# ScalarE's mask of a step, ahead of or behind the normalisation of a row

**Trace summary.** How to read it: one execution, slowest core, us unless ns; L and a number is a source line. 1 busy time by engine, 2 the same in 40 slices (tenths; PEclk the granted TensorE clock), 3 DMA queues, 4 the chain that set the end, 5 groups by cost and what they waited for, 6 DMA issues and landing times.

```text
span 1027.6 us, 22454 instructions
## 1 busy us (share of the span) xinstructions
PE 884.7 (86%) x7316; PEld 748.6 (73%) x7316; DVE 783.6 (76%) x2014; ACT 520.4 (51%) x775; POOL 162.1 (16%) x582
## 2 busy tenths in 40 slices
PE   6598898798798888898888988889988889888997
PEld 4387787687687777687777777768777777777776
DVE  4877777777787777677777877777877777888882
ACT  5554455455555545554554554555455455454431
POOL 0001111111111111111111111111111111111111
PEclk9689998999999999899899999989998999999999
DMA  9898777877777878758777778776788687698411
GB/s 322 122 265 187 212 195 177 219 173 192 223 180 191 207 164 208 221 150 225 178 187 208 190 186 206 180 220 196 173 204 195 163 227 209 162 220 194 156 42 42
DMA packets 141032, 194.48 MB, mean 189 GB/s; under 512 B 21536, under 2 KB 71456, under 8 KB 140960
## 3 DMA queue, kind: packets, MB, share of 16 engines
q1 hardware_dynamic: 107168, 176.70, 67.2%
q10 hardware_dynamic: 33792, 16.85, 7.1%
HBM read 176.69 MB, written 16.84 MB: 188 GB/s over the span
## 4 chain that ended last, share of the span: by engine, by line
issue 55%; POOL 13%; ACT 12%; DVE 7%; PE 5%; POOLq 2%; ACTq 1%; DVEq 0%
ACT mask L626 10%; POOL rs L418 6%; POOL nm L420 2%; POOL nb L422 2%; POOL ve L415 2%; DVE ps_e L765 2%; POOLq L262 1%; PE acc L508 1%; PE acc L506 1%; PE acc L510 1%; DVE w L780 1%; DVE yb L708 1%; POOL words L407 1%; ACT xT L593 1%; DVE st L714 1%
## 5 line engine op out<-in xcount | busy, mean ns | idle before, releaser
L508 PE MATMUL acc<-v,w 128*128 128x257 f16 x2048 | 575.4, 281 | 0.0
L506 PE MATMUL acc<-v,w 128*128 128x257 f16 x2048 | 572.3, 279 | 0.0
L510 PE MATMUL acc<-v,w 128*128 128x257 f16 x2048 | 567.8, 277 | 0.0
L780 DVE SCALAR_TENSOR_TENSOR w<-s1r,cq,ps_e 128x512 f32<-128x512 f32 x512 | 348.0, 742 | 2.7
L626 ACT ACTIVATE mask<-adj_q,consts 128x2048 uint8<-128x2048 int32 x124 | 320.2, 2582 | 23.4 <-ACT yb L577 22.7
L577 ACT ACTIVATE yb<-yb,nb,rs 128x256 f32<-128x256 f32 x128 | 76.9, 601 | 444.7 <-POOL nb L422 444.7
L506 PEld LDWEIGHTS acc<-v,w 128*128 128x128 f16 x2048 | 203.9, 100 | 35.7
L510 PEld LDWEIGHTS acc<-v,w 128*128 128x128 f16 x2048 | 206.7, 101 | 31.2
L508 PEld LDWEIGHTS acc<-v,w 128*128 128x128 f16 x2048 | 204.2, 100 | 31.0
L455 PE MATMUL ps_c<-ident,code 128*128 128x128 f32 x128 | 31.7, 335 | 116.4 <-DVE ps_e L765 105.6
L415 POOL TENSOR_TENSOR ve<-mv,consts 128x1 f32<-128x1 f32 x128 | 24.5, 192 | 665.9 <-DVE mv L720 665.9
(11 more groups left out here) (63 smaller groups left out, 436.6 us busy)
## 6 DMA issues: line engine op xcount, KB each, us to landing
adj_q<-in_adj SPq DMA_DIRECT2D x128, 1024.0 KB, 6.8
xr<-in_x SPq DMA_DIRECT2D x34, 512.0 KB, 9.4
out_y<-yb ACTq DMA_DIRECT2D x32, 512.0 KB
xg<-in_x SPq DMA_DIRECT2D x31, 512.0 KB, 9.3
s1r<-s_rows SPq DMA_DIRECT2D x31, 256.0 KB, 8.2
s_rows<-words ACTq DMA_DIRECT2D x32, 2.0 KB
w_sb<-in_L_gnn_W SPq DMA_DIRECT2D x1, 256.0 KB, 2.7
a_sb<-in_L_gnn_a SPq DMA_DIRECT2D x1, 2.0 KB, 2.5
```

The source lines that it names most:

```text
L506: mm = pe.matmul(out, w_half[:, gpar, t, HIGH, c * P:(c + 1) * P], v[:, par, t, HI, 0:DV], start=(t == 0), stop=False)
L508: mm = pe.matmul(out, w_half[:, gpar, t, HIGH, c * P:(c + 1) * P], v[:, par, t, LO, 0:DV], start=False, stop=False)
L510: mm = pe.matmul(out, w_half[:, gpar, t, LOW, c * P:(c + 1) * P], v[:, par, t, HI, 0:DV], start=False, stop=(t == NT - 1))
L780: last = nc.vector.scalar_tensor_tensor(out=w[:, slot, c * TQ + j], in0=s1r[:, slot], scalar=cq[:, c % 2, j:j + 1], in1=edge_bytes[:, j * ...
```

**Old kernel.**

| what | value |
|---|---|
| time, median of 3 | 1027.42 us |
| profiled execution: time, span | 1029.44 us, 1027.6 us |
| PE, DVE, ACT, POOL busy | 884.7, 783.6, 520.4, 162.1 us |
| PE, DVE, ACT, POOL share of span | 86%, 76%, 51%, 16% |
| mean granted TensorE clock | 0.935 |
| PE idle before the code transposes (L455), for DVE's unpacking (L765) | 105.6 us |
| DVE idle before the fold (L743), for ACT's mask (L626) | 100.3 us |
| DVE idle before x_low (L676), for ACT's copy (L593) | 88.6 us |
| ACT idle before the normalisation (L577), for POOL (L422) | 444.7 us |
| DMA | 194.48 MB, mean 189 GB/s |

**Task.**

```python
Wh = jnp.einsum('bnd,od->bno', h, W)
s1 = Wh @ a1
s2 = Wh @ a2
e = jax.nn.leaky_relu(s1[:, :, None] + s2[:, None, :], negative_slope=ALPHA)
e = jnp.where(adj > 0, e, NEG_INF)
attention = jax.nn.softmax(e, axis=-1)
h_prime = jnp.einsum('bij,bjd->bid', attention, Wh)
...
x = _layernorm(x + _L0_gnn_ref(x, adj, L0_gnn_W, L0_gnn_a), axis=-1)
```

**Modification.** On ScalarE's queue the activation that makes a mask is issued before the activation that normalises a row. Both are the same instructions with the same waits; no other queue changes.

```diff
                         nc.scalar.activation(vt[:, HI, 0:DV], bank[:, NX:NX + DV], ACT.Identity,
                                              scale=dj[:, i:i + 1]).then_inc(hi_ok, 1)
-                    if at.main and at.after_first:
-                        normalise(at)
                     if at.mask:
 
                         slot = (c + 3) % TQ
@@ -626,6 +624,8 @@
                         nc.scalar.activation(
                             bytes_of[:, slot * QC * R:(slot + 1) * QC * R].rearrange("p (j r) -> p r j", r=R),
                             adj_q[:, slot], ACT.Sign, bias=consts[:, 5:6]).then_inc(mask_ok, 1)
+                    if at.main and at.after_first:
+                        normalise(at)
```

**Predicted.** The prediction took a ring through four engines as the pace before and TensorE, at 6.35 us a step, as the limit after. Saving 123 x (7.63 - 6.35) = 157 us gives 870 us; some 15 us of waits make 885 us, range 863 to 925.

**Outcome.** Change in run time: -15.0%.

The kernel after takes 872.95 us (median of 4 runs, 871.84 to 874.68), the kernel before, timed beside it, 1026.74 us. The ratio is 0.8501, with a 95% interval of 0.8479 to 0.8523: 15% faster, and inside the forecast range of 863 to 925 us. The profiled execution has a span of 872.1 us.

A forecast was written before the change was run, and what follows sets the result against it.

The forecast's parts named there:

- A step of 6.35 us, TensorE's own work: After the change TensorE limits: 5.31 us for 48 products, 0.89 for transposes and projection, about 0.15 for code transposes.
- the estimate of 0.15 us a step: TensorE's code transposes, put at about 0.15 us of a 6.35 us step.
- The forecast saving: Over 123 steps, each falls from 7.63 to 6.35 us, saving 157 us, to 870 us.
- TensorE pays for its pauses twice, by idle time and by running slower after each: Before the change TensorE pauses before its code transposes, 105.6 us in all, and runs slower after each pause.
- Some 15 us for waits between nearly full engines: Added to 870 us for waits between TensorE, VectorE at 94% busy and nearly full DMA engines.
- One ring through four engines: VectorE's variance, GpSimd's scale and bias, ScalarE's normalisation, mask and copy, VectorE again: one turn 7.08 us, sets the pace.
- 4.5 us once the mask is out: The 7.08 us ring without its 2.56 us mask leaves about 4.5 us, so TensorE then limits.
- The prediction's mean of 6.0 us for VectorE's work: VectorE has about 6.0 us of work a step by its busy share, making it 94% busy after the change.
- The way to a slower kernel, a pause of TensorE in every step: Denser order makes TensorE pause every step, losing 2.56 us each: 8.9 us a step, about 1183 us; chance of slower 0.02.

**Why the prediction was right, and where its picture was not.**

**The main cause.** The kernel before was paced by VectorE's work together with its waits for ScalarE, not by TensorE: of the 15.27 us of two steps 12.07 us are VectorE's own work (no run took any of it away), and nearly all of the rest is time in which it waited. ScalarE's mask stood behind a normalisation that had to wait for GpSimd (444.7 us of ScalarE's idle time), though the data of the mask were there: put first, it starts 1.60 us before VectorE ends the moments of a row, where it had started 2.16 us after. In every fourth step the store behind the normalisation held it up as well, 22.7 us in all. In every second step VectorE folds two masks, and waited 100.3 us in all for them; in the other steps it waited for ScalarE's copy of the transposed tile behind the mask, 88.6 us. So it unpacked late, and TensorE paused 105.6 us before its code transposes. With the mask first, the waits are 0.9, 21.0 and 2.5 us, and a step is 6.33 in place of 7.63 us. That ScalarE's lateness is the cause was shown by adding one 0.39 us instruction behind each mask: 20.8 us slower in the old order, no change in the new (872.50 us). That TensorE's work was not the cause was shown by leaving out a sixth of its products: 6 us in the old order, 43 us in the new. The Trainium skill, TensorE: Matmul & The Clock Gate, in its section Architectural detail: the array is 16× 32×32, not 1× 128×128, says that the queues of ScalarE and VectorE are strictly first in, first out; the trace agrees, with those 444.7 us in which ScalarE stood idle before the normalisation and never took the mask behind it first.

**A step of 6.35 us, TensorE's own work.** Right: 6.33 us from mask to mask, with TensorE busy 40.00 of 40 us at a granted clock of 1.00 in eight of the nine stretches of 40 us that were read (the ninth has a pause of 6.45 us). Its own steps, from projection to projection, were 6.43 and 6.21 us in turn. Of the three terms, 5.31 us for the products and 0.89 us for transposes and projection come to the 6.21 us of a step without code transposes; the estimate of 0.15 us a step for these measured 0.11 us. The forecast saving, 123 steps x 1.28 = 157 us, measured 160.7 us, less 5.2 us lost outside the stretch of the masks.

**TensorE pays for its pauses twice, by idle time and by running slower after each.** Right in the main, and now with a size: of the 155.5 us by which the span fell, 98.9 us are idle time of TensorE (142.9 to 44.0 us) and 56.6 us are busy time (884.7 to 828.1 us) for the same instructions, at a mean clock of 0.981 in place of 0.935. The ratio of the two clocks alone would take 884.7 to 843 us, an estimate, so some 42 of the 56.6 us; what the rest is was not separated. "After each" was wrong: after a pause of 2.65 us in the kernel before the clock stayed at 1.00.

**Some 15 us for waits between nearly full engines.** The prediction added them to 870 us. This term was the miss, and about all of the 12 us between 885 and 872.95 us. VectorE is busy 37 to 38 us in 40 and the DMA engines 0.92 to 0.99, but neither passed waits of any size on to TensorE: from 60 us to the last step it waited 1.2 us for a transfer and not at all for VectorE. The room is 0.58 us in two steps: with a sixth of TensorE's products left out, two steps fell from 12.65 to 12.07 us and no further, at VectorE's own work.

**One ring through four engines (VectorE's moments, GpSimd's scale, ScalarE's normalisation, mask and copy, VectorE again), and 4.5 us once the mask is out.** The direction was right, the picture too simple in two ways. First, in the steps with a fold VectorE waits for the mask itself, and the copy is not in the path: the extra instruction behind the mask lengthened only the wait for the copy, by 0.31 us in 62 steps (19 of the 20.8 us), and left the fold's wait at 1.94 us. The prediction had the fold only as added work. Second, the 4.5 us was never the next bound. VectorE's own work from the moments of one row to those of the next is 5.37 us without a fold and 6.5 us with one, 6.8 to 6.9 us in every second of these, together 12.07 us for two steps. (The prediction's mean of 6.0 us for VectorE's work was right; what was missing is that it bounds each turn of the ring by itself.) So a mask moved in every second step doesn't save its 2.58 us: with the new order in one half of the steps the kernel took 924.34 us (1.72 us off two steps), in the other half 940.28 us (1.47 us off), where a ring that averages over steps would have given 873 to 890 us for either. The forecast was not hurt by this only because TensorE's 12.65 us for two steps lies above VectorE's 12.07 us.

**The way to a slower kernel, a pause of TensorE in every step (8.9 us a step, 1183 us).** It didn't come: TensorE's wait before the code transposes fell to 2.5 us.

**What to carry to other kernels.**

On an in-order queue, look for an instruction that is ready but stands behind one that waits for another engine; idle time ended by a small engine (here GpSimd, 16% busy) is the sign, and it costs only if somebody waits for what stands behind. Before forecasting from a dependency loop that gets shorter, take the next bounds as well: the own work of each engine between the same two points, step by step and not on average, and the longest of these per round is the new pace. The busiest engine need not be the limit: TensorE was busy 86% of the time, and taking a sixth of its products away brought 0.6%; after the change, with TensorE busy 95%, the same cut brought 4.9%. The Trainium skill, Perfetto Trace Analysis, section Identifying the Most-Contended Engine, says to optimise first the engine with the highest occupancy, but to judge TensorE by its weight loads and its share of the peak, and not by the busy time of its matmuls. The trace agrees that this busy time misleads; by the weight loads TensorE stood at 73% before, under VectorE's 76%, and no run here took work from VectorE. The order of two instructions on ScalarE, 51% busy, brought 15%.

**What the runs showed of the hardware.**

TensorE's clock didn't fall with each of its pauses, and the length of the pause alone didn't tell which. In the kernel before, a pause of 3.19 us before the code transposes was followed by products of 0.42 us, at a granted clock of 0.60 over the next 7 us. A pause of 2.23 us was followed by 0.76 over 7 us, but one of 2.65 us, 15 us earlier, by 1.00 over the next 3 us and after. The timeline of that kernel, TensorE, and its windows:

```profile
502.54 0.69 PE L455 MATMUL ps_c<-ident,code 128*128 128x128 f32 x2 [3.19 <-DVE ps_e L765]
...
504.75 0.42 PE L506 MATMUL acc<-v,w 128*128 128x257 f16 x1
...
533.60 0.44 PE L455 MATMUL ps_c<-ident,code 128*128 128x128 f32 x2 [2.65 <-DVE ps_e L765]
...
548.69 0.44 PE L455 MATMUL ps_c<-ident,code 128*128 128x128 f32 x2 [2.23 <-DVE ps_e L765]
```

```profile
503.00:510.00 7.00, 7.00 (x41) 5.23 (x40) 5.35 (x15) 4.06 (x6) 1.12 (x4) 0.60 0.72 83
533.90:537.00 3.10, 3.10 (x31) 2.73 (x30) 3.09 (x7) 1.44 (x2) 1.12 (x4) 1.00 0.94 86
549.00:556.00 7.00, 7.00 (x51) 5.57 (x49) 5.40 (x14) 4.08 (x6) 1.12 (x4) 0.76 0.38 134
```

In the kernel with the mask first in every second step, a pause of 1.16 us was followed by products at full speed, at 1.00:

```profile
510.05 0.44 PE L455 MATMUL ps_c<-ident,code 128*128 128x128 f32 x2 [1.16 <-DVE ps_e L767]
...
511.21 0.27 PE L506 MATMUL acc<-v,w 128*128 128x257 f16 x1
```

```profile
510.00:517.00 7.00, 6.95 (x63) 6.19 (x64) 5.33 (x14) 4.99 (x7) 1.12 (x4) 1.00 0.63 198
```

The full clock is the 2.4 GHz level; the half is 1.2 GHz, and the products in it started 0.215 us apart in place of 0.11 us.

The same transfers took longer, and almost nobody waited for them. The loads of the adjacency landed 11.3 us after issue in place of 6.8, at 223 GB/s over the span in place of 189, and ScalarE's mask waited 1.4 us for them in all: by the program, each slot is asked for four steps ahead, about 25 us.

An instruction of ScalarE costs its queue less than its busy time: the extra one behind each mask takes 0.39 us and, in the old order, delayed the copy behind it by some 0.3 us.
